# A routed expert layer in blocks of 128 rows instead of 256, with outputs two blocks behind

**Profile.** The page is one execution under the profiler, slowest core; times in us unless marked ns, Lnnn a source line. Parts: engine busy times, 40 slices in busy tenths (PEclk is TensorE's granted clock), DMA queues, the critical chain, the costliest instruction groups (busy, mean ns, idle before and its releaser), DMA issues. The chain is left out here.

```text
span 604.2 us, 15616 instructions
## 1 busy us (share of the span) xinstructions
PE 391.7 (65%) x4790; PEld 337.5 (56%) x4791; DVE 408.7 (68%) x1227; ACT 274.3 (45%) x611; POOL 347.4 (57%) x392
## 2 busy tenths in 40 slices
PE   0321130799768788778695993605997777989940
PEld 0321130687557667667394893504986566878830
DVE  8878587378876668999489768731654335677726
ACT  1221280499776456455323610502664435656620
POOL 2312487677777678655300005775777777688760
PEclk9999999999998999999655555555999999999985
DMA  7998011332223499991370301113332323344527
GB/s 212 408 414 347 31 45 48 97 89 84 86 79 88 114 365 378 319 302 54 90 219 3 131 14 38 44 53 88 92 87 79 87 79 97 99 122 116 162 63 208
DMA packets 77283, 83.53 MB, mean 138 GB/s; under 512 B 9113, under 2 KB 67633, under 8 KB 76721
## 3 DMA queue, kind: packets, MB, share of 16 engines
q1 hardware_dynamic: 65090, 58.09, 30.2%
q0 software_dynamic: 11520, 24.73, 12.2%
q10 hardware_dynamic: 624, 0.08, 0.1%
HBM read 47.91 MB, written 34.96 MB: 137 GB/s over the span
## 5 line engine op out<-in xcount | busy, mean ns | idle before, releaser
L477 POOL DMA_INDIRECT pair_y<-ysb,rowid x184 | 178.8, 971 | 75.2 <-issue 49.7
L1042 PE MATMUL bank<-w2p,hsplit 128*128 x1472 | 137.4, 247 | 41.2 <-DVE hsplit L867 39.4
L466 POOL DMA_INDIRECT slot_x<-xrow,slots x128 | 128.2, 1001 | 40.1 <-issue 34.4
L867 DVE SCALAR_TENSOR_TENSOR hsplit<-bank,hsplit 128x512 f16<-128x512 f32 x184 | 119.4, 685 | 44.7 <-ACT hsplit L582 42.9
L1042 PEld LDWEIGHTS bank<-w2p,hsplit 128*128 128x128 f16 x1472 | 112.5, 98 | 63.8 <-issue 54.5
L1042 PE MATMUL bank<-xt,w1p 128*128 128x256 f16 x1104 | 140.6, 279 | 1.1 <-ACT xt L575 1.1
L1042 PEld LDWEIGHTS bank<-xt,w1p 128*128 x1104 | 105.5, 100 | 15.1 <-issue 1.5
L582 ACT ACTIVATE hsplit<-bank 128x512 f16<-128x512 f32 x184 | 106.6, 599 | 10.1 <-PE bank L1042 6.1
L591 ACT ACTIVATE ysb<-bank 128x256 f32<-128x256 f32 x92 | 35.5, 385 | 116.6 <-PE bank L1042 85.9
L575 ACT ACTIVATE xt<-bank 127x512 f16<-127x512 f16 x92 | 54.5, 595 | 48.5 <-PE bank L1094 47.4
L531 ACT ACTIVATE hsplit<-xa,nmr,rstd 128x128 f32<-128x128 f32 x80 | 37.3, 492 | 77.7 <-DVE nmr L683 54.9
(11 more groups left out here) (143 smaller groups left out, 410.8 us busy)
## 6 DMA issues: line engine op xcount, KB each, us to landing
toep<-kern_d SPq DMA_DIRECT2D x16, 896.0 KB
slot_x<-toep SPq DMA_DIRECT2D x4, 2967.0 KB, 19.1
xs<-slot_x SPq DMA_DIRECT2D x92, 129.0 KB
toep<-in_L_ffn_W_dram SPq DMA_DIRECT2D x2, 2048.0 KB, 14.2
yg<-pair_y POOLq DMA_DIRECT2D x32, 128.0 KB
toep<-kern_d SPq DMA_DIRECT2D x2, 2048.0 KB, 8.4
pair_y<-ysb,rowid POOLq DMA_INDIRECT x184
xa<-in_L_attn_x_dram SPq DMA_DIRECT2D x4, 512.0 KB, 7.0
```

The costliest lines, as they stand in the source:

```text
L466: pool.indirect_dma_start(out=slot_x[layer][g], out_offset=bass.IndirectOffsetOnAxis(ap=slots[:, q, k, t:t + 1].bitcast(U32), axis=0), in_ ...
L477: pool.indirect_dma_start(out=pair_y[layer][g], out_offset=bass.IndirectOffsetOnAxis(ap=row, axis=0), in_=ysb[:, n % YS_RING, a, :], in_of ...
L867: V.scalar_tensor_tensor(hl[:, v % 2, half], HB[2 * (v % 2) + j][:, :], 0.0, hh[:, v % 2, half], ALU.max, ALU.subtract).then_inc(s_hl, 1)
L1042: return nc.tensor.matmul(o, lhsT=a, rhs=b, start=start, stop=stop)
```

**Starting point.**

| what | value |
|---|---|
| median of 3 runs | 605.34 us (603.78 to 609.55) |
| the profiled execution: time / span | 606.09 us / 604.2 us |
| TensorE matmul busy | 391.7 us (65%) |
| VectorE busy | 408.7 us (68%) |
| ScalarE busy | 274.3 us (45%) |
| GpSimd busy | 347.4 us (57%) |
| L477, scatter of the outputs, x184 | 178.8 us |
| L466, scatter of the inputs, x128 | 128.2 us |
| L867, VectorE split of the hidden values, x184 | 119.4 us |
| L582, ScalarE ReLU, x184 | 106.6 us |

**Task.**

```python
def _L0_ffn_ref(x, W1, b1, W2, b2, Wg, bg):
    ...
    gate_scores = jax.nn.softmax(jnp.einsum('btc,ce->bte', x, Wg) + bg, axis=-1)
    h = jax.nn.relu(jnp.einsum('btc,ech->bteh', x, W1) + b1)
    expert_out = jnp.einsum('bteh,ehc->btec', h, W2) + b2
    topk_scores, topk_idx = jax.lax.top_k(gate_scores, TOP_K)
    top_probs = jax.nn.softmax(topk_scores, axis=-1)
    sel = jnp.take_along_axis(expert_out, topk_idx[..., None], axis=2)
    out = jnp.sum(sel * top_probs[..., None], axis=2)
    return out
...
x = x + 0.5 * _L0_ffn_ref(_layernorm(x, axis=-1), ...)
x = x + _L0_attn_ref(_layernorm(x, axis=-1), ...)
x = x + 0.5 * _L0_ffn_ref(_layernorm(x, axis=-1), ...)
```

**Modification.** A block has 128 rows, and a group 39 blocks (156 in the kernel for 92). The inner block of TensorE's first product has 128 columns; the second product adds hidden-high x W2-high, hidden-low x W2-high and hidden-high x W2-low into the same 128 columns, where it had written the third part beside them for VectorE to add. ScalarE's copy alone now fills `ysb`, and GpSimd scatters a block with one indirect DMA. TensorE runs a block's second product two blocks behind its first instead of one, with four buffers of hidden values instead of two. The second group's input scatters are spread over 27 blocks of the first, one a block, instead of over 16; the combining beside the second group begins at its block 8 instead of 3. The ring of loaded results has 8 places in `yg` for both groups; it had 4, and for the second group 4 more in `xs`.

```diff
-BR = 2 * P
+BR = P
 ROUND = 4
 NB = (TG * P * TOP_K - E) // BR + E
 ROW = 2 * D + 2
...
-XS_RING, YS_RING, XN_RING, YG_RING, XNT_RING = 4, 4, 4, 4, 3
+XS_RING, YS_RING, XN_RING, YG_RING, XNT_RING = 4, 4, 4, 8, 3
+HRING, LAG = 4, 2
...
-            TD = T_PLACES * TC // ((ROUNDS - 2) * ROUND)
+            TD = 2 * T_PLACES * TC // ((ROUNDS - 2) * ROUND)
...
-                pool.wait_ge(s_yc, n + 1)
-                for a in range(2):
-                    row = rowid[:, n % YS_RING, a:a + 1].bitcast(U32)
-                    pool.indirect_dma_start(
-                        out=pair_y[layer][g], out_offset=bass.IndirectOffsetOnAxis(ap=row, axis=0),
-                        in_=ysb[:, n % YS_RING, a, :], in_offset=None).then_inc(s_yst[a][n % YS_RING], 16)
+                pool.wait_ge(s_ya, n + 1)
+                pool.wait_ge(s_rowid, n + 1)
+                row = rowid[:, n % YS_RING:n % YS_RING + 1].bitcast(U32)
+                pool.indirect_dma_start(
+                    out=pair_y[layer][g], out_offset=bass.IndirectOffsetOnAxis(ap=row, axis=0),
+                    in_=ysb[:, n % YS_RING, :], in_offset=None).then_inc(s_yst[n % YS_RING], 16)
...
                 done_dmas = 0
                 for i in range(NB):
-                    upto = min(TG * TOP_K, 8 + 3 * i // 2)
+                    upto = min(TG * TOP_K, 5 + i)
                     scatter(layer, 1, range(done_dmas, upto))
                     done_dmas = upto
                     scatter_outputs(layer, 0, i)
                 for i in range(NB):
-                    if i < TG:
...
+                    if 0 <= i - 3 < TG:
+                        outputs_of_tile(pool, layer, 0, i - 3)
...
-                        act.wait_ge(s_h, 2 * n - 2)
+                        act.wait_ge(s_h, n - 1)
                     nc.scalar.activation(xt[0:CH, v % 2, :], XB[v % 2][0:CH, 0:BR].bitcast(F16), ACT.Copy).then_inc(s_xtc, 1)
 
                 def relu(n, v):
-                    for j in range(2):
-                        act.wait_ge(s_h, 2 * n + j + 1)
-                        if not first(n, 2) and j == 0:
-                            act.wait_ge(s_y, n - 1)
-                        nc.scalar.activation(hh[:, v % 2, j * 512:(j + 1) * 512], HB[2 * (v % 2) + j][:, :],
-                                             ACT.Relu).then_inc(s_relu, 1)
+                    act.wait_ge(s_h, n + 1)
+                    if not first(n, HRING):
+                        act.wait_ge(s_y, n - HRING + 1)
+                    nc.scalar.activation(hh[:, v % HRING, :], HB[v % HRING][:, :], ACT.Relu).then_inc(s_relu, 1)
 
                 def output(n, v):
                     act.wait_ge(s_y, n + 1)
                     if not first(n, YS_RING):
-
-                        for a in range(2):
-                            act.wait_ge(s_yst[a][v % YS_RING], (n - v % YS_RING) * (16 // YS_RING))
-                    nc.scalar.activation(ysb[:, v % YS_RING, :, :],
-                                         YB[v % 2][:, :].rearrange("p (a s c) -> p a s c", a=2, s=2)[:, :, 0, :],
-                                         ACT.Copy).then_inc(s_ya, 1)
+                        act.wait_ge(s_yst[v % YS_RING], (n - v % YS_RING) * (16 // YS_RING))
+                    nc.scalar.activation(ysb[:, v % YS_RING, :], YB[v % 2][:, 0:D], ACT.Copy).then_inc(s_ya, 1)
...
-                        if not start or u:
-                            output(n0 + u - 1, v - 1)
+                        if not start or u >= LAG:
+                            output(n0 + u - LAG, v - LAG)
                 run_rounds(act, base, blocks)
-                output(base + NB - 1, base + NB - 1)
+                for i in range(NB - LAG, NB):
+                    output(base + i, base + i)
...
-                    for j in range(2):
-                        half = slice(j * 512, (j + 1) * 512)
-                        dve.wait_ge(s_relu, 2 * n + j + 1)
-                        V.scalar_tensor_tensor(hl[:, v % 2, half], HB[2 * (v % 2) + j][:, :], 0.0, hh[:, v % 2, half],
-                                               ALU.max, ALU.subtract).then_inc(s_hl, 1)
-
-                def output(n, v):
-                    dve.wait_ge(s_ya, n + 1)
-                    y = YB[v % 2][:, :].rearrange("p (a s c) -> p a s c", a=2, s=2)
-                    place = ysb[:, v % YS_RING, :, :]
-                    V.tensor_tensor(place, y[:, :, 1, :], place, ALU.add).then_inc(s_yc, 1)
+                    dve.wait_ge(s_relu, n + 1)
+                    V.scalar_tensor_tensor(hl[:, v % HRING, :], HB[v % HRING][:, :], 0.0, hh[:, v % HRING, :],
+                                           ALU.max, ALU.subtract).then_inc(s_hl, 1)
 
                 def keep_rows(n, v):
+                    dve.wait_ge(s_xs[v % XS_RING], (n - v % XS_RING) * (16 // XS_RING) + 16)
                     if not first(n, YS_RING):
-                        for a in range(2):
-                            dve.wait_ge(s_yst[a][v % YS_RING], (n - v % YS_RING) * (16 // YS_RING))
-                    V.tensor_copy(rowid[:, v % YS_RING, :].rearrange("p (a c) -> p a c", c=1),
-                                  xs[:, v % XS_RING, :, 2 * D:].bitcast(I32)).then_inc(s_rowid, 1)
+                        dve.wait_ge(s_yst[v % YS_RING], (n - v % YS_RING) * (16 // YS_RING))
+                    V.tensor_copy(rowid[:, v % YS_RING:v % YS_RING + 1], xs[:, v % XS_RING, 2 * D:].bitcast(I32)).then_inc(s_rowid, 1)
...
-                        if not start or u:
-                            output(n0 + u - 1, v - 1)
                         keep_rows(n0 + u, v)
...
-            LOAD_TIME = 3
+            LOAD_TIME = 8
...
-                    for a in range(2):
+                    for s in range(2):
+                        last = nc.tensor.transpose(b[0:CH, s * P:(s + 1) * P], xs[:, v % XS_RING, s * P:s * P + CH], ident16[:, :])
+                    last.then_inc(s_xt, 1)
+
+                def hidden(n, v, e):
+
+                    for k in range(HC):
                         for s in range(2):
-                            at = s * BR + a * P
-                            last = nc.tensor.transpose(b[0:CH, at:at + P], xs[:, v % XS_RING, a, s * P:s * P + CH], ident16[:, :])
-                    last.then_inc(s_xt, 1)
-
-                def hidden(n, v, e):
+                            pe.lower_val(e * P * 2 + (nc.lookup_mloc(f"w1p{s}{k}").addr + 2 * (P - 1)))
                     pe.wait_ge(s_xtc, n + 1)
+                    if not first(n, HRING):
+                        pe.wait_ge(s_hl, n - HRING + 1)
+                    b = HB[v % HRING]
                     xh, xl = xt[:, v % 2, 0:BR], xt[:, v % 2, BR:2 * BR]
-                    for j in range(2):
-                        b = HB[2 * (v % 2) + j]
-                        if not first(n, 2):
-                            pe.wait_ge(s_hl, 2 * n + j - 3)
-                        for k in (2 * j, 2 * j + 1):
-                            o = b[:, (k % 2) * BR:(k % 2 + 1) * BR]
-                            wh, wl = w1p[0][k][:, bass.ds(e * P, P)], w1p[1][k][:, bass.ds(e * P, P)]
-                            mm(o, wh, xh, True, False)
-                            mm(o, wh, xl, False, False)
-                            last = mm(o, wl, xh, False, True)
-                        last.then_inc(s_h, 1)
+                    for k in range(HC):
+                        o = b[:, k * BR:(k + 1) * BR]
+                        wh, wl = w1p[0][k][:, bass.ds(e * P, P)], w1p[1][k][:, bass.ds(e * P, P)]
+                        mm(o, wh, xh, True, False)
+                        mm(o, wh, xl, False, False)
+                        last = mm(o, wl, xh, False, True)
+                    last.then_inc(s_h, 1)
 
                 def output(n, v, e):
-                    pe.wait_ge(s_hl, 2 * n + 2)
+                    parts = [w2p[k][:, bass.ds(e * 2 * D + s * D, D)] for k in range(HC) for s in range(2)]
+                    for part in parts:
+                        pe.lower_ap(part)
+                    pe.wait_ge(s_hl, n + 1)
                     if not first(n, 2):
-                        pe.wait_ge(s_yc, n - 1)
-
-                    b = YB[v % 2][:, :].rearrange("p (a s c) -> p a s c", a=2, s=2)
+                        pe.wait_ge(s_ya, n - 1)
+
+                    o = YB[v % 2][:, 0:D]
                     for k in range(HC):
-                        both, high = w2p[k][:, bass.ds(e * 2 * D, 2 * D)], w2p[k][:, bass.ds(e * 2 * D, D)]
-                        for a in range(2):
-                            at = slice(k * BR + a * P, k * BR + (a + 1) * P)
-
-                            mm(b[:, a, :, :].rearrange("p s c -> p (s c)"), hh[:, v % 2, at], both, k == 0 and a == 0, False)
-                            mm(b[:, a, 0, :], hl[:, v % 2, at], high, False, False)
-
-                    row = b2rows[:, :].rearrange("p (a c) -> p a c", a=1).to_broadcast([P, 2, D])
```

(91 more changed lines are left out.)

4 lines of the change are left out of this document (removed).

**Effect.** Run time went up by 2.2%.

The change made the kernel slower. It took 619.57 us (618.28 to 620.37, 4 runs) against 605.92 us before (603.78 to 609.55, 4 runs), a ratio of 1.022 with a 95% interval of 1.016 to 1.027. The profiled execution took 618.28 us, its span 616.5 us.

What follows compares the result with a forecast made beforehand. The prediction took GpSimd's scatters to bound the expert stages: 28 fewer at 1.26 us save 18 us in layer 1 and 12 in layer 0, less 3 for handing over, so -27 us and 578 us, between 562 and 600 us.

Steps and rivals of the forecast that it cites:

- 27 in all: Whole kernel: 18 us gained in layer 1, 12 in layer 0, 3 us given back, so -27 us and 578 us.
- GpSimd sets the pace in the expert stages, 1.26 us a scatter: Expert stages: GpSimd's scatters begin 1.26 us apart, 0.96 work and 0.30 issue; TensorE could take 256 rows every 2.97 us.
- 28 fewer output scatters are worth 18 us in layer 1 and 12 in layer 0: Expert stages: 39 output scatters a group for 46; saves 18 us in layer 1 and 12 of 18 in layer 0.
- TensorE needs 1.5 us a block, with an allowance 1.7, so 66 us for a group: Expert stages: half of 2.97 us a block, 1.7 allowed; 66 us for 39 blocks against 68 for 23.
- The allowance: TensorE in the expert stages: 1.7 us a block instead of 1.5, for dynamic weights and waits.
- Handing over with shorter rings gives back 3 us: Ends of groups: handing over there, with shorter rings, costs some 3 us of the gain.
- The ring: Shorter rings, counted with handing over at the ends of groups as a loss of some 3 us.
- VectorE takes over for part of layer 0: Layer 0, beside the second group: VectorE, filled with combining and convolution input, sets the pace partly; 12 of 18 us gained.
- layer 0's 12 us: Layer 0: the gain from fewer output scatters, counted as 12 of 18 us because VectorE takes over for part.
- The way to the other side: Expert stages: fixed block cost does not halve; 2.3 us a block, 179 us a layer, 635 us; slower by over 1%: 0.11.
- the smaller prefetch: Expert stages: the smaller xs prefetch, named among the fixed costs of a block that do not halve.
- the 328 it assumed: Expert stages before the change: taken as about 160 and 168 us for the two layers.

**Why the prediction was wrong.**

The prediction was 578 us, faster by 27; the kernel took 619.6 us and is slower by 2%.

**The main cause.** The time went up because TensorE waited for the blocks' loads. The change kept four places for the rows that a block loads, but a place now holds 128 rows instead of 256, so the loads run ahead by half the time. A place is freed only through a block's first product, ReLU, split and row copy, and a load took another 1.85 to 3.06 us to land. Blocks of 3 us hid that loop; blocks of 1.5 us do not. With eight places instead of four and nothing else, the kernel went from 617.1 to 596.5 us and was faster than before (ratio 0.984). A second delay stood in the same loop: the row copy waited for older output scatters to land. With a place for every block's row numbers and still four for its rows, the kernel took 610.6 us; with the row copy then merely moved ahead of the split it took 597.5 us (the ratio to before fell from 1.006 to 0.986). Before the change TensorE's waits for these loads were 18.4 us in 7 waits in all, after it 75.9 us in 66; a single wait at the very start is 14.4 and 14.0 us of them.

That is not the whole miss. With eight places and the row copies free of the scatters the kernel took 588.7 us, still 10.7 above the forecast. Its four expert stages were 338.2 us for 346.2 before, 8.0 us shorter, where the prediction had booked 27 in all.

Point by point:

- *GpSimd sets the pace in the expert stages, 1.26 us a scatter.* Right for the kernel before where it counted most: 71 instructions of GpSimd in the 89.1 us of layer 1's first group, 1.25 us each. In layer 1's second group too it was busy 58.0 of 76.3 us and spent 17.9 us on issue. Fewer scatters did lower its work by what was said, 151.4 us for 178.8. But it then handed the pace on, and the time did not follow its work.
- *28 fewer output scatters are worth 18 us in layer 1 and 12 in layer 0.* Too large already by its own counting. Half of them lie in the first groups, but there the change also moves more of the second group's input scatters inside the stretch (by the loop 27 for 24), so that 4 GpSimd instructions go and not 7, 5 us a group and not 9; the windows count 68 and 69 instructions for 71. Even with the load and row waits removed, the first groups took 86.7 and 88.8 us for 89.1 and 88.8, and layer 0's second group 93.1 for 92.0. Only layer 1's second group gained by much, 69.6 us for 76.3.
- *TensorE needs 1.5 us a block, with an allowance 1.7, so 66 us for a group.* This is the step that failed. The bare 1.5 us is what the traces show (1.51 to 1.52 us between neighbours), but the second groups took 106.6 and 77.8 us, 2.7 and 2.0 us a block. The allowance held no term for the load loop. Free of it and of the row waits, layer 1's group took 69.6 us; the rest over 58.9 (39 x 1.51) is mostly at the ends of rounds of four blocks, 0.4 to 1.55 us each, 8.7 us in nine of them. There are 10 rounds a group now for 6, and the prediction had no term for that either; before, the five ends of this group cost 5.2 us over TensorE's step of 2.97.
- *Handing over with shorter rings gives back 3 us.* The ring was named, and priced by the ends of groups, though it acts at each block.
- *VectorE takes over for part of layer 0.* Right, and for more of the gain than was set aside. Over layer 0's second group it was less busy than before, 65.49 us for 77.72, but from 250 to 280 us of the span it was busy 9.2 to 9.3 us in every 10, as it had been before (9.3 to 9.5). With the load and row waits removed it was so still, TensorE waited 13.2 us for its split there, and nothing of layer 0's 12 us came. It also did harm by its order: the row copy that frees a load stands behind its other work. The large Toeplitz transfers between the loads made this stage 10.0 us longer, measured by moving them away; whether through the queue or the DMA engines that all transfers share was not separated.
- *The way to the other side: a cost that does not halve, among it the smaller prefetch, 2.3 us a block and 635 us.* The rate came true: the four stages, 365.6 us for 156 blocks, are 2.34 us a block. The prediction gave it as the strongest way to be wrong, at a chance of 0.11 for slower by over 1%. Its total was too high, since the stages before, by the windows, were 346.2 us, not the 328 it assumed, and the change gave back 6.9 us outside them: 3.2 before layer 1's first product and 3.7 behind the last one, where GpSimd's last scatter now follows TensorE by 1.5 us instead of 5.3.

What stays open: the cost of a round's end on TensorE was read from timelines and not taken apart. In layer 1's second group, with both delays removed, the two ends with a branch back cost 1.4 and 1.55 us and most ends without one 0.8 to 0.9, so over half of it is something else that happens once in four blocks. In layer 0's second group 93.1 us remain with nearly all waits for loads gone; the trace points to VectorE's work for part of it, but no run moved that work. The four places of `ysb` also hold half the rows now: in the same kernel ScalarE waited 52.2 us in 47 waits for scatters to land before it filled one (30.5 us in 14 waits before the change), and TensorE waited 19.6 us in layer 0's first group for ScalarE's copy of the transposed rows. What more places there would bring was not tried.

**What to carry to other kernels.**

When a block is made smaller, multiply every ring by the same factor or show that its loop still fits: add up the time from the use of a place to its being free to the next landing, and divide by the number of blocks in flight. Do not count on a landing time that shrinks with the bytes: here a load of 64.5 KB still took 1.85 to 3.06 us. A ring that was ample at 3 us a block can be the limit at 1.5.

Look at what frees a buffer, not only at who reads it. Here it was a copy of 0.14 us that stood behind 0.69 us of other work and its inputs; moving it brought about 12 us, where four more places brought 20.6.

When an engine is found to set the pace, lowering its work is worth only the distance to the next limit, and that limit has to be worked out for the block's new size. Count also what the schedule moves into the stretch.

**What the runs showed of the hardware.**

TensorE's clock paid for idle time as well. In layer 0's second group its mean granted clock fell from 0.99 to 0.92. Waits for loads are not all of the reason: with eight places for the loads it waited 0.3 us for them there and the clock was still 0.93; it then waited 14.4 us for VectorE's split. The timeline of TensorE after the change, and the windows around it:

```profile
255.36 0.83 PE L1011 MATMUL bank<-w2p,hsplit 128*128 x12
256.03 0.22 PE L1011 MATMUL bank<-b2rows,sel 128*128 128x128 bf16 x1
259.14 0.48 PE L1061 MATMUL bank<-ident,xs 128*127 128x128 f16 x2 [2.89 <-DMA xs<-slot_x]
259.50 1.46 PE L1011 MATMUL bank<-xt,w1p 128*128 128x128 f16 x12
```

```profile
255.00:259.00 4.00, 1.25 (x23) 1.07 (x20) 3.55 (x17) 1.20 (x4) 3.37 (x4) 1.00 0.94 300
259.00:262.00 3.00, 2.86 (x26) 2.80 (x27) 2.79 (x10) 0.98 (x2) 0.13 (x1) 0.50 0.79 182
```

After an idle time of 2.89 us for one load, the next block ran at 0.50 of the full clock, 1.2 GHz, and its twelve products of 128 columns took 1.46 us instead of 0.83. The Trainium skill, "TensorE: Matmul & The Clock Gate", section "Part 1: The HAM clock gate (the "warmup" mystery)", puts it that the engine's clock is gated by how busy it has been; the trace agrees, with these two windows. A wait can cost more than its own length.
